# One-hots of a graph kernel in bf16, and another order of the small loads and record stores at its start

## The chip, the cores and the metric

The kernel runs on one core of a Trainium2 chip. The metric is the device time of one execution in microseconds (us). TensorE is called PE, VectorE DVE, ScalarE ACT, GpSimd POOL, SyncE SP.

## The reference, cut to what matters

Four graph layers run over 3125 nodes of 64 features and 53125 edges, which are sorted by destination. Every layer gathers the features of each edge's source and sums them by destination; after each comes a layer norm.

```
src, dst, w        # 53125 edges, dst ascending
L0 (three times):  h = relu((segment_sum(h[src] * w, dst) + h) @ w1 + b1) @ w2 + b2, relu between
L1 (twice):        mean by (dst, edge type) of h[src] @ W_r[type], + root, + residual
L2:                symmetric-normalised segment_sum(h[src], dst), PReLU
L3:                relu(segment_sum(hW[type, src], dst) + h0 @ W_self + bias) + h0
```

The change touches only how the kernel turns the edge list into dense matrices: for L0 a matrix of weights w (float32) and for L2 a matrix of counts (bf16), rows by source, columns by destination. Summation is then a matrix product.

## The kernel before, in words

**The build.** Columns are made in 13 groups (`NDG`) of 256 destinations, a group in 16 units, a unit in 4 tiles of 4 destinations (196 units, 782 tiles; the last group has 4 units). Each partition half (64 slots) of a tile holds the edges of two destinations. For a unit u, `cells` on DVE makes three float32 operations: `cell_hot` (which of 50 cells: 25 source blocks times 2 destinations), `src_hot` (which of 128 rows of the block), and `cell_hot` times the weight. `build` on PE multiplies, per tile and half, the 64x128 `src_hot` by the 64x100 `cell_hot`, into the PSUM pairs of `ring`; in the trace one float32 product is two records, each with its weight load. `evict` on ACT copies a unit in four operations to `dense_w` (float32) and `dense_c` (bf16). Between the builds PE also multiplies the group before (`agg`, four products behind every second unit), with `hidden`, `gin_out` and `turn_out` of the group before that. When a group's evictions are done, SP stores both its matrices to memory (L562, L564). The two hot buffers hold units u and u - 1, so `cells(u)` waits until unit u - 2 is built.

**What feeds it.** Every 128 tiles (32 units) are a batch c, of 7. `count(c)` on DVE compares sampled destinations with three limits per partition, two of which give the row numbers that POOL then uses to gather the batch's edge records (`gather_records`); ACT copies two fields, `take` on DVE makes the third and the degrees, PE turns the three fields (`turn_fields`), ACT keeps them (`keep_fields`), and `cells` reads them. Each engine runs its own list in order; semaphores join the lists.

**The start.** SP loads edges and node features, stores the samples, loads samples 0 and 1, and then issues three record stores in a row (L532: 32, 48 and 48 partitions) and samples 2 and 3. ACT takes the edge weights and then issues 31 loads of weights and biases (L782 to L791) before it copies the transposed features (`turn_x`, L799). PE waits for all 31 at unit 18 (`weights_in`).

**After the build** the kernel runs L0's other two passes from the stored matrices, then the other layers; the change touches none of that.

Of the kernel before, what the change touches and what calls it, by code (L numbers as in the profile page):

```python
# [34 lines left out]
BF16 = mybir.dt.bfloat16  # L35
I32 = mybir.dt.int32
ALU = mybir.AluOpType
# [3 lines left out]
D = 64  # L41
# [7 lines left out]
BLK = 125  # L49
# [24 lines left out]
def bass_gnn(nc, A, out, scratch):  # L74
# [47 lines left out]
    with ExitStack() as ctx:  # L122
# [95 lines left out]
        iota_r = sb("iota_r", [128, 128])  # L218
        iota_q = sb("iota_q", [128, NQ])
# [15 lines left out]
        with ExitStack() as early:  # L235
# [3 lines left out]
            src_hot = under("src_hot", [128, 2, UNIT_TILES, 128])  # L239
            cell_hot = under("cell_hot", [128, 2, UNIT_TILES, 2 * NQ])  # L240
            fields = under("fields", [128, 3, NBATCH * BATCH])
# [262 lines left out]
        def _(sp):  # L504
# [26 lines left out]
            for first, count, done in ((0, 32, "records_begun"), (32, 48, "scratch_out"), (80, 48, "scratch_out")):  # L531
# [3 lines left out]
                  .then_inc(sem(done), 16)  # L535
            load_samples(2)
            load_samples(3)
# [144 lines left out]
        def _(pool):  # L682
# [7 lines left out]
            pool.iota(iota_r[:, :], pattern=[[1, 128]], base=0, channel_multiplier=0,  # L690
                      allow_small_or_imprecise_dtypes=True).then_inc(sem("pool_made"), 1)
            pool.iota(iota_q[:, :], pattern=[[int(FAR), NQ // 2], [1, 2]], base=0, channel_multiplier=0,
# [26 lines left out]
            def gather_records(c):  # L719
# [5 lines left out]
                for h in range(2):  # L725
                    pool.indirect_dma_start(  # L726
                        out=rec_k[:, c % 2, h, :], out_offset=None, in_=rec_d[:, :],
# [48 lines left out]
        def _(act):  # L776
# [4 lines left out]
            for tile, weight in small:  # L781
                act.dma_start(tile[0:weight.shape[0], :], weight).then_inc(sem("weights_in"), 16)  # L782
            for p in GIN:
                act.dma_start(gin_w1[p][D:128, :], A[f"L0_gnn_w{p + 1}1"]).then_inc(sem("weights_in"), 16)
            for tile, bias in cols:
                act.dma_start(tile[:, :], bias.rearrange("(d a) -> d a", a=1)).then_inc(sem("weights_in"), 16)  # L786
            act.dma_start(gcn_b[:, :], A["L2_gnn_b"].rearrange("(a d) -> a d", a=1).to_broadcast([BLK, D]))\
               .then_inc(sem("weights_in"), 16)
            act.dma_start(prelu_a[:, :], A["L2_gnn_prelu_a"].rearrange("(a d) -> a d", a=1)
                          .to_broadcast([BLK, 1])).then_inc(sem("weights_in"), 16)  # L790
            act.dma_start(w8[:, :].rearrange("d (r k) -> d r k", k=D),  # L791
                          A["L3_gnn_W_rel"].rearrange("r d k -> d r k")).then_inc(sem("weights_in"), 16)

            def turn_x(done):

# [1577 lines left out]
```

## Time and profile before

| | us |
|---|---|
| median of 3 runs (lowest to highest) | 2619.72 (2618.47 to 2624.19) |
| the profiled execution | 2616.8 |
| its span | 2615.0 |
| first `cells` begins | 52.9 |
| group 0 evicted, store issued | 85.9 |
| group 11 evicted, store issued | 398.2 |

The page cuts the span into 40 slices of 65.4 us; the build fills the first six. The rest of the time lies behind it and follows when it ends, because SP loads the stored matrices back only after the last store has landed.

### The profile page before, as it was taken

The numbers are of one execution on the slowest core, as the hardware profiler recorded it, in microseconds if no ns is written. First come the engines' busy times: TensorE is split into PE (matmuls) and PEld (weight loads), VectorE is DVE, ScalarE is ACT, GpSimd is POOL, SyncE is SP. The second block draws the span as 40 slices with busy tenths as digits, with TensorE's granted clock in tenths as the row PEclk, the third lists the DMA queues.
The fourth block names the chain that finished last, engine by engine and source line by source line (L and its number), as shares of the span: only waits on it lengthen the run. The fifth ranks groups of instructions, "written<-read, shape, count | busy, mean of one in ns | idle before, by whom it ended". The sixth has DMA issues, their size and how long they took to land.

```text
span 2615.0 us, 32567 instructions
## 1 busy us (share of the span) xinstructions
PE 1774.9 (68%) x10480; PEld 1136.9 (43%) x10480; DVE 1334.9 (51%) x3752; ACT 545.4 (21%) x1672; POOL 1206.5 (46%) x1287
## 2 busy tenths in 40 slices
PE   1888996789896577777764555556578655555554
PEld 1766774455563344444442333333345333333332
DVE  4777774752555455556553455455533233433441
ACT  1555662211442211121120000000012100000000
POOL 1000000000001777777764777777720177777775
PEclk9899998889998788888896777766779766676665
DMA  6444548988699144444444111111126211111111
GB/s 163 174 171 164 211 175 276 393 327 364 225 323 287 38 140 122 122 136 139 122 119 131 27 26 27 26 26 27 26 71 210 89 28 28 28 28 28 28 28 22
DMA packets 128381, 332.96 MB, mean 127 GB/s; under 512 B 75592, under 2 KB 82864, under 8 KB 108093
## 3 DMA queue, kind: packets, MB, share of 16 engines
q1 hardware_dynamic: 84509, 288.72, 31.2%
q0 software_dynamic: 40608, 42.35, 8.2%
q8 instruction: 64, 1.05, 0.2%
q10 hardware_dynamic: 3156, 0.48, 0.1%
q14 instruction: 44, 0.36, 0.0%
HBM read 154.83 MB, written 176.62 MB: 127 GB/s over the span
## 4 chain that ended last, share of the span: by engine, by line
POOL 43%; PE 24%; issue 17%; DVE 8%; DMA 4%; ACTq 1%; SPq 1%; ACT 1%; POOLq 0%; DVEq 0%
POOL msgs L756 43%; PE sum_ps L1254 6%; PE tab_ps L1233 6%; DMA dense_w<-dense_w_d 2%; PE tab_ps L1366 2%; PE sum_ps L1366 1%; PE tab_ps L1482 1%; PE sum_ps L1605 1%; PE tab_ps L1581 1%; ACTq L786 1%; DVE under_mark L1670 1%; PE tab_ps L1583 1%; DVE src_hot L1724 1%; DVE cell_hot L1722 1%; DVE cell_hot L1727 1%
## 5 line engine op out<-in xcount | busy, mean ns | idle before, releaser
L1429 PE MATMUL sum_ps<-hot,msgs 128*64 128x200 f32 x2496 | 730.2, 460 | 502.8 <-DMA msgs<-table_t,rows_now 205.3
L1429 PEld LDWEIGHTS sum_ps<-hot,msgs 128*64 128x64 f32 x2496 | 436.4, 187 | 744.5 <-DMA msgs<-table_t,rows_now 223.6
L756 POOL DMA_INDIRECT msgs<-table_t65a,rows_now x416 | 399.9, 961 | 666.8 <-DMA table_t65a<-table_blk 540.4
L756 POOL DMA_INDIRECT msgs<-table_t,rows_now x416 | 392.7, 944 | 286.1 <-DMA table_t<-table_blk 159.7
L756 POOL DMA_INDIRECT msgs<-table_t65b,rows_now x416 | 392.7, 944 | 158.6 <-issue 125.9
L1983 DVE TENSOR_SCALAR hot<-aux_ps,rel_now,w_now 128x200 f32<-128x200 f32 x832 | 339.9, 474 | 2.7
L1233 PE MATMUL tab_ps<-cell_hot,src_hot 64*128 64x100 f32 x2348 | 222.9, 289 | 40.7 <-DVE cell_hot L1727 40.4
L1233 PEld LDWEIGHTS tab_ps<-cell_hot,src_hot 64*128 64x128 f32 x2348 | 198.2, 198 | 81.3 <-DVE cell_hot L1727 67.3
L1997 DVE TENSOR_TENSOR acc<-acc,sum_ps 64x200 f32 (+1 forms) x78 | 27.5, 353 | 350.7 <-PE sum_ps L1429 344.7
L1254 PE MATMUL sum_ps<-dense_w,x_nm 125*64 125x256 f32 (+1 forms) x1300 | 174.0, 384 | 0.4 <-DVE x_nm L1742 0.4
L1980 DVE TENSOR_SCALAR hot<-aux_ps,rel_now 128x200 f32<-128x200 f32 x416 | 144.9, 416 | 0.9
L726 POOL DMA_INDIRECT rec_k<-records_d,row_idx x14 | 16.7, 1193 | 275.7 <-DVE row_idx L1678 235.7
L1724 DVE TENSOR_TENSOR src_hot<-iota_r,fields 128x512 f32<-128x512 f32 x196 | 133.6, 681 | 0.0
L838 ACT ACTIVATE dense_w<-tab_ps 128x200 f32<-128x200 f32 x294 | 104.3, 355 | 138.1 <-PE tab_ps L1233 136.4
L975 ACT ACTIVATE rows_now<-row 128x16 int32 (+1 forms) x78 | 16.7, 215 | 547.9 <-PE sum_ps L1429 543.9
L2139 DVE COPY table_blk<-tab_ps 125x512 f32<-125x512 f32 x100 | 69.1, 691 | 99.2 <-PE tab_ps L1482 94.4
L1233 PE MATMUL aux_ps<-cell_hot,src_hot 64*128 64x100 f32 x780 | 118.1, 295 | 0.0
L1722 DVE TENSOR_TENSOR cell_hot<-iota_q,fields 128x200 f32<-128x200 f32 x196 | 71.1, 363 | 74.7 <-PE aux_ps L1233 46.1
L1254 PEld LDWEIGHTS sum_ps<-dense_w,x_nm 125*64 125x64 f32 x1300 | 88.7, 139 | 45.8 <-issue 10.9
L1254 PE MATMUL sum_ps<-dense_w,hws_nm 125*64 125x256 f32 (+1 forms) x650 | 88.7, 403 | 26.7 <-DMA dense_w<-dense_w_d 26.7
L838 ACT ACTIVATE dense_c<-tab_ps 128x200 bf16<-128x200 f32 x294 | 103.8, 353 | 0.0
L1233 PEld LDWEIGHTS aux_ps<-cell_hot,src_hot 64*128 64x128 f32 x780 | 101.4, 198 | 0.0
(236 smaller groups left out, 2406.1 us busy)
## 6 DMA issues: line engine op xcount, KB each, us to landing
dense_w<-dense_w_d SPq DMA_DIRECT2D x24, 3200.0 KB, 13.4
dense_w_d<-dense_w SPq DMA_DIRECT2D x12, 3200.0 KB, 10.3
table_t65b<-table_blk SPq DMA_DIRECT2D x25, 924.0 KB
table_t65b<-table_blk SPq DMA_DIRECT2D x25, 896.0 KB
dense_c_d<-dense_c SPq DMA_DIRECT2D x12, 1600.0 KB, 14.4
cnt_in<-dense_c_d SPq DMA_DIRECT2D x12, 1600.0 KB, 7.1
table_t65a<-table_blk SPq DMA_DIRECT2D x13, 924.0 KB
table_t65a<-table_blk SPq DMA_DIRECT2D x13, 896.0 KB
```

The lines of the kernel that those rows point to most:

```text
L756: pool.indirect_dma_start(out=msgs[:, u, j, :], out_offset=None, in_=table[:, :], in_offset=bass.IndirectOffsetOnAxis(ap=rows_now[:, u, j: ...
L838: last = act.activation(place, cells[:, :, kind], ACT.Copy)
L1233: last = pe.matmul(ring[u % 2][h][:, 2 * NQ * t:2 * NQ * (t + 1)], src_hot[half, u % 2, t, :], cell_hot[half, u % 2, t, :])
L1254: last = pe.matmul(sum_ps[m % 2][half, 0:real(g)], turned[p][:, a, :], columns(tile, g, BLK)[:, a, 0:real(g)], start=(a < 2), stop=(a >= N ...
L1366: last = pe.matmul(wide_ring[n % 6][0:BLK, 0:w], x_part[b % 2][:, :], w_part[:, o:o + w], start=(k == 0), stop=(k == 2))
L1429: last = pe.matmul(sum_ps[u][0:D, 0:WIN], msgs[:, u, j, :], hot[:, u, j, :], start=(j == 0), stop=(j == TILE - 1))
L1722: dve.tensor_tensor(plain, iota_q[:, :].unsqueeze(1).to_broadcast([128, n, NQ]), each(1, NQ), ALU.is_equal).then_inc(sem("plain_cells"), 1)
L1724: dve.tensor_tensor(src_hot[:, u % 2, 0:n, :], iota_r[:, :].unsqueeze(1).to_broadcast([128, n, 128]), each(0, 128), ALU.is_equal)
L1980: last = dve.tensor_scalar(hot[:, u, j, :], columns, rel_now[:, u, j:j + 1], None, ALU.is_equal)
L1983: last = dve.tensor_scalar(hot[:, u, j, :], columns, rel_now[:, u, j:j + 1], w_now[:, u, j:j + 1], ALU.is_equal, ALU.mult)
L1997: dve.tensor_tensor(at(acc, base, WIN), at(acc, base, WIN), sum_ps[u][0:D, 0:WIN], ALU.add).then_inc(sem("added"), 1)
L2139: dve.tensor_copy(table_blk[0:BLK, o:o + w], tab_ps[c % 3][0:BLK, 0:w])\
```

## The change

- `src_hot`, `cell_hot`, `fields` and the two counters `iota_r`, `iota_q` become bf16, with the 4 tiles of a unit as innermost dimension (before: the 128 rows or 50 cells). Hot buffers go from 2 to 3, and `cells(u)` waits for unit u - 3.
- The weight is kept as the sum of three bf16 parts: `split_fields` (new, three DVE operations per batch, behind unit 24 of 32). The third operation of `cells` makes 600 elements where it made 200, the others 200 and 512 as before. A tile and half then take three products where it was one: 100 columns (cells, first part), 50 and 50 (second and third part, added on).
- The field that names the cell becomes a number from 1 to 50 (or 0): three more DVE operations in `take`. PE's `turn_fields` waits for the end of `take`, and `turn_out` for the batch's split.
- `count(c)` gives the row numbers after two comparisons. For c = 0 and 1 the third runs behind units 0 and 1.
- SP issues the 31 small loads, between samples 2 and samples 3; ACT issues none. Record stores 2 and 3 wait until the first gather has landed, and that gather reads only the rows of the first store.

```diff
-            src_hot = under("src_hot", [128, 2, UNIT_TILES, 128])
-            cell_hot = under("cell_hot", [128, 2, UNIT_TILES, 2 * NQ])
+            src_hot = under("src_hot", [128, 3, 128, UNIT_TILES], BF16)
+            cell_hot = under("cell_hot", [128, 3, 4 * NQ, UNIT_TILES], BF16)
+            fields = under("fields", [128, 5, NBATCH * BATCH], BF16)
...
+            store_records(0, 32, "records_begun")
+            sp.wait_ge(sem("recs_in", 0), 32)
+            store_records(32, 48, "scratch_out")
+            store_records(80, 48, "scratch_out")
             load_samples(2)
+            for tile, weight in small:
+                sp.dma_start(tile[0:weight.shape[0], :], weight).then_inc(sem("weights_in"), 16)
...
             load_samples(3)
...
-                    for h in range(2):
...
-                        last = pe.matmul(ring[u % 2][h][:, 2 * NQ * t:2 * NQ * (t + 1)],
-                                         src_hot[half, u % 2, t, :], cell_hot[half, u % 2, t, :])
+                    for first, end in ((0, 2), (2, 3), (3, 4)):
+                        for h in range(2):
...
+                            last = pe.matmul(ring[u % 2][h][:, o:o + NQ * (end - first)],
+                                             src_hot[half, u % 3, :, t],
+                                             cell_hot[half, u % 3, NQ * first:NQ * end, t],
+                                             start=(first == 0), stop=(end == 4))
...
+            def split_fields(c):
...
+                dve.tensor_tensor(away[:, 0, :], aux_ps[1][:, 2 * BATCH:3 * BATCH], fields[:, 2, batch],
+                                  ALU.subtract).then_inc(step(), 1)
+                settle()
+                dve.tensor_copy(fields[:, 3, batch], away[:, 0, :]).then_inc(step(), 1)
+                settle()
+                dve.tensor_tensor(fields[:, 4, batch], away[:, 0, :], fields[:, 3, batch], ALU.subtract)\
+                   .then_inc(sem("fields_split"), 1)
...
-                if u >= 2:
-                    dve.wait_ge(sem("built", 0), u - 1)
+                if u >= 3:
+                    dve.wait_ge(sem("built", 0), u - 2)
...
+                dve.tensor_tensor(
+                    cell_hot[:, u % 3, NQ:4 * NQ, 0:n].rearrange("p (k q) t -> p k q t", q=NQ),
+                    plain.unsqueeze(1).to_broadcast([128, 3, NQ, n]),
+                    fields[:, 2:5, first:first + n].unsqueeze(2).to_broadcast([128, 3, NQ, n]), ALU.mult)\
                    .then_inc(sem("cells"), 1)
```

On PE, a tile of unit 0 stood so before (halves alternate between two PSUM banks; the two rows are one tile):

```order
L1233 MATMUL tab_ps0<-cell_hot,src_hot 128x100 [waits s_x_fm_done,s_cells]
L1233 MATMUL tab_ps1<-cell_hot,src_hot 128x100
```

and stands so now:

```order
L1243 MATMUL tab_ps0<-cell_hot,src_hot 128x100 [waits s_x_fm_done,s_cells]
L1243 MATMUL tab_ps1<-cell_hot,src_hot 128x100
L1243 MATMUL tab_ps0<-cell_hot,src_hot 128x50
L1243 MATMUL tab_ps1<-cell_hot,src_hot 128x50
L1243 MATMUL tab_ps0<-cell_hot,src_hot 128x50
L1243 MATMUL tab_ps1<-cell_hot,src_hot 128x50
```

A tile has gone from two products to six, in the same two banks.

On SP, between the first record store and the first matrix store, the list before was:

```order
L532 DMA records_d<-rec_e 1664x1x192 [waits s_w_taken,s_recs_made]
L532 DMA records_d<-rec_e 2496x1x192 x2
L519 DMA smp_b0<-samples_d 128x1536 [waits s_counted]
L519 DMA smp_b1<-samples_d 128x1536 [waits s_counted]
L562 DMA dense_w_d<-dense_w0 128x6400 [waits s_evicted,s_pool_made]
```

and is now (of the 31 small loads the first, a bias, and the last stand here):

```order
L534 DMA records_d<-rec_e 1664x1x192 [waits s_w_taken,s_recs_made]
L534 DMA records_d<-rec_e 2496x1x192 [waits s_recs_in_0]
L534 DMA records_d<-rec_e 2496x1x192
L519 DMA smp_b0<-samples_d 128x1536 [waits s_counted]
L545 DMA gcn_w<-in_L2_gnn_W_dram 64x64
...
L549 DMA b_enc<-in_L3_gnn_b_enc_dram 64x1
...
L554 DMA w8<-in_L3_gnn_W_rel_dram 64x8x64
L519 DMA smp_b1<-samples_d 128x1536 [waits s_counted]
L581 DMA dense_w_d<-dense_w0 128x6400 [waits s_evicted,s_pool_made]
```

The small loads stand behind samples 2 and ahead of samples 3 and of the first matrix store.

On DVE, around units 0 to 2, the list is now (`s_samples_in_0` is the landing of samples 2):

```order
L1750 TENSOR_TENSOR fields<-away,fields 128x128 [waits s_dve_steps]
L1767 TENSOR_TENSOR cell_hot<-iota_q,fields 128x200 [waits s_fields_split,s_x_fm_done]
L1769 TENSOR_TENSOR src_hot<-iota_r,fields 128x512
L1771 TENSOR_TENSOR cell_hot<-cell_hot,fields 128x600 [waits s_plain_cells]
L1684 TENSOR_SCALAR under_mark,found<-smp_b0,below 128x1280 [waits s_dve_steps]
...
L1684 TENSOR_SCALAR under_mark,found<-smp_b0,below 128x1536 [waits s_dve_steps,s_samples_in_0]
```

The third comparison of batch 0 has moved behind unit 0, and samples 2, which SP loads only after it, is needed behind unit 2.

## Rows read from the trace of the kernel before

**Rows 1.** The page, busy tenths and granted PE clock in 40 slices:

```profile
PE   1888996789896577777764555556578655555554
...
PEclk9899998889998788888896777766779766676665
```

**Rows 2.** Timeline of SP: start, duration, line, out<-in; matrix stores of groups 0, 8, 11:

```profile
85.89 0.32 SPq L562 DMA_DIRECT2D dense_w_d<-dense_w  x1
...
318.22 0.32 SPq L562 DMA_DIRECT2D dense_w_d<-dense_w  x1
...
398.18 0.32 SPq L562 DMA_DIRECT2D dense_w_d<-dense_w  x1
```

**Rows 3.** Timelines of SP, ACT, POOL and DVE in the first 62 us:

```profile
13.86 12.81 SPq L532 DMA_DIRECT2D records_d<-rec_e  x3
26.71 13.20 SPq L519 DMA_DIRECT2D smp_b<-samples_d  x2
...
24.33 17.26 ACTq L786 DMA_DIRECT2D gin_b<-in_L_gnn_b_dram  x6
41.62 0.74 ACTq L786 DMA_DIRECT2D rg_b<-in_L_gnn_bias_dram  x1
...
46.22 1.05 ACT L799 ACTIVATE x_fm<-tab_ps 64x500 f32<-64x500 f32 x2 [36.50 <-issue]
...
24.82 1.10 POOL L726 DMA_INDIRECT rec_k<-records_d,row_idx  x1 [19.60 <-DMA records_d<-rec_e]
...
35.20 0.41 DVE L1686 TENSOR_SCALAR field_k<-rec_k,below 128x64 f32<-128x64 f32 x2 [6.70 <-DMA rec_k<-records_d,row_idx]
...
52.91 0.37 DVE L1722 TENSOR_TENSOR cell_hot<-iota_q,fields 128x200 f32<-128x200 f32 x1 [15.77 <-ACT fields L818]
```

**Rows 4.** Chain of waits, a gather's landing far behind the build: start, us, what:

```profile
1123.26 2.44 DMA msgs<-table_t65a,rows_now
```

**Rows 5.** Timeline of PE, 97 to 106 us: two units and their products of the group before:

```profile
96.95 0.35 PE L1233 MATMUL tab_ps<-cell_hot,src_hot 64*128 64x100 f32 x1
...
98.91 1.08 PE L1254 MATMUL sum_ps<-dense_w,x_nm 125*64 125x256 f32 x8
99.93 0.35 PE L1233 MATMUL tab_ps<-cell_hot,src_hot 64*128 64x100 f32 x1
```

**Rows 6.** Timeline of PE elsewhere: 53-column products, bf16 (2056 us), float32 (655 us):

```profile
2057.69 0.19 PE L1581 MATMUL tab_ps<-cnt_in,hws_hi_mid 125*128 125x53 bf16 x1
...
2057.87 0.18 PE L1583 MATMUL tab_ps<-cnt_in,hws_lo 125*128 125x53 bf16 x1
...
655.79 0.44 PE L1254 MATMUL sum_ps<-dense_w,x_nm 125*64 125x53 f32 x8
...
659.52 0.79 PE L1254 MATMUL sum_ps<-dense_w,x_nm 125*64 125x53 f32 x18
```

**Rows 7.** Timeline of DVE, one unit that waits for nothing, and the next:

```profile
319.00 0.37 DVE L1722 TENSOR_TENSOR cell_hot<-iota_q,fields 128x200 f32<-128x200 f32 x1 [0.18 <-PE tab_ps L1233]
319.28 0.68 DVE L1724 TENSOR_TENSOR src_hot<-iota_r,fields 128x512 f32<-128x512 f32 x1
319.88 0.36 DVE L1727 TENSOR_TENSOR cell_hot<-cell_hot,fields 128x200 f32<-128x200 f32 x1
320.16 0.36 DVE L1722 TENSOR_TENSOR cell_hot<-iota_q,fields 128x200 f32<-128x200 f32 x1
```

**Rows 8.** Groups of instructions on DVE: line, operation, shapes, count | busy us, mean ns:

```profile
L1670 DVE TENSOR_SCALAR_CACHE_REDUCE under_mark<-smp_b,below 128x1536 bf16<-128x1536 f32 x12 | 21.7, 1809 | 0.3
...
L1698 DVE TENSOR_TENSOR away<-away,field_k 128x128 f32<-128x128 f32 x7 | 2.0, 292 | 0.2
...
L1692 DVE TENSOR_SCALAR away<-field_k 128x128 f32<-128x128 f32 x7 | 1.6, 227 | 0.2
```

**Rows 9.** Timeline of ACT, two evictions in a row:

```profile
329.07 0.35 ACT L838 ACTIVATE dense_w<-tab_ps 128x200 f32<-128x200 f32 x1 [0.61 <-PE tab_ps L1233]
329.31 0.34 ACT L838 ACTIVATE dense_c<-tab_ps 128x200 bf16<-128x200 f32 x1
```

More of the change, by code:

```diff
@@ L530, in _, with store_records @@
             per = SPAN // ROW
-            for first, count, done in ((0, 32, "records_begun"), (32, 48, "scratch_out"), (80, 48, "scratch_out")):
+            def store_records(first, count, done):
                 sp.dma_start(rec_d[first * per:(first + count) * per, :].rearrange("(p i) n -> p i n", i=per),
@@ L780, in _ @@
                            ACT.Copy).then_inc(sem("w_taken"), 1)
[L781 to L792, printed above, removed]
             def turn_x(done):
@@ L1700, in take @@
                 settle()
+                dve.scalar_tensor_tensor(out=away[:, 1, :], in0=away[:, 1, :], scalar=-2.0 / FAR,
+                                         in1=away[:, 2, :], op0=ALU.mult, op1=ALU.add).then_inc(step(), 1)
                 for h in range(2):
-                    for x in range(2):
-                        last = dve.tensor_scalar(away[:, x, SLOT * h:SLOT * (h + 1)],
+                    for x, tile in ((0, away[:, 0, :]), (1, field_k[:, 1, :])):
+                        last = dve.tensor_scalar(tile[:, SLOT * h:SLOT * (h + 1)],
@@ L1704, in take @@
                                                  away[:, 2, SLOT * h:SLOT * (h + 1)], float(x), 0.0,
                                                  ALU.is_equal, ALU.add, accum_out=degree[:, c, h, x:x + 1])
-                last.then_inc(sem("degrees_made"), 1)
+                last.then_inc(step(), 1)
+                settle()
+                dve.tensor_tensor(away[:, 0, :], away[:, 0, :], field_k[:, 1, :], ALU.add)\
+                   .then_inc(step(), 1)
+                settle()
+                dve.scalar_tensor_tensor(out=field_k[:, 1, :], in0=away[:, 1, :], scalar=1.0,
+                                         in1=away[:, 0, :], op0=ALU.add, op1=ALU.mult)\
+                   .then_inc(sem("degrees_made"), 1)
@@ L1784, in _ @@
                .then_inc(step(), 1)
-            count(1)
+            count_below(1, 0)
+            count_below(1, 1)
+            find_rows(1)
             take(0)
+            split_fields(0)
             dve.wait_ge(sem("x_fm_done"), XBANKS)
@@ L1791, in _ @@
                     cells(u)
+                    if u < 2:
+                        count_below(u, 2)
+                        end_count(u)
                     if g >= 1 and i == 15:
@@ L1800, in _ @@
                         take(c)
+                    if c < NBATCH and u % 32 == 24:
+                        split_fields(c)
             keep_nodes(NDG - 3)
```

90 lines of the change are left out of this document (56 added, 34 removed).

## The prediction

> **What bounds the kernel now.** I read the page's slices first, then the timelines of SP, PE, DVE and ACT inside the build, then the first 62 us.
>
> The build takes the first 400 us, and PE is 90% busy there at a granted clock near 1.0, so 2.4 GHz [rows 1]. SP's matrix stores mark the groups: group 0 is evicted at 85.9 us, group 8 at 318.2, group 11 at 398.2 [rows 2]. The last three take 26.65 us each ((398.2 - 318.2) / 3); the eleven groups 1 to 11 take 312.3 us, 28.4 on average. The difference, 312.3 - 11 x 26.65 = 19 us, lies in the three groups with a full `count`: some 6.4 us each.
>
> Inside a group PE sets the pace. Two units and four products of the group before take 99.93 - 96.95 = 2.98 us, of which the four products take 99.93 - 98.91 = 1.02; a unit's `build` is so (2.98 - 1.02) / 2 = 0.98 us [rows 5]. DVE makes an unhindered unit in 320.16 - 319.00 = 1.16 us [rows 7], and the first row there ends a wait for PE. ACT starts an eviction every 0.24 us [rows 9], four a unit, so just under 1.0 us. All three are close, so whatever makes PE faster is soon limited by the others.
>
> A group on PE is then 16 x 0.98 = 15.7 us of build, 25 products of the group before at 1.02 / 4 = 6.4, and 4.5 us for the rest (`hidden`, `gin_out`, `turn_out`, transposes and waits).
>
> At the start, the first `cells` begins at 52.9 us although its gathered records landed at 35.2: it waits for ACT, whose 31 small loads end only when its copies of x begin at 46.2 [rows 3]. Six of those loads took 17.3 us while the record stores ran, another 0.74 us later [rows 3].
>
> **The change, part by part.**
>
> *Products.* A unit goes from 8 products (16 float32 records) to 24 bf16 ones, each with a 128-column weight load. The nearest rows for such a pair are the 53-column bf16 products with 128-column weights: 8 of them start from 2057.69 to 2057.87, 0.18 / 7 = 25 ns apart [rows 6]. That is a short burst. For a longer one: 18 float32 records of 53 columns end after 0.79 us, 8 after 0.44, so 35 ns more for each [rows 6]. I take 30 ns, hence 24 x 30 = 0.72 us a unit (0.60 to 0.84) for 0.98. The 100-column pairs need more array time than the 50-column ones, but the two halves run beside each other, as the paired records of now do. Reading with a step of four elements has no row; it cannot gain, and a loss is covered by the first rival.
>
> The Trainium skill, "TensorE: Matmul & The Clock Gate", section "Back-to-back issue gap", puts a stream of weight loads and products of 128 columns at about 81 ns each. By that an estimate for a unit is 24 x 81 = 1.94 us, and the kernel would be some 140 us slower than now; the first rival below is this mechanism priced from rows. The rows above, at 25 to 35 ns, disagree for this kind of product, and the measurement decides: 0.01 of that rival's chance.
>
> *One-hots.* DVE's operations have 200, 512 and 600 elements. Between the starts in rows 7 lie 0.28 us for 200 and 0.60 for 512, so 1.03 ns an element and 0.07 us fixed. At that rate a unit takes 0.28 + 0.60 + 0.69 = 1.57 us. At half of it per element it takes 0.17 + 0.34 + 0.38 = 0.89 us. No row has two all-bf16 operands, so these are the ends. I take 0.9: DVE takes 292 ns for 128 elements from two float32 tensors and 227 from one [rows 8]; the difference, 65 ns, is 64 elements at 1.03, so one stream runs at two elements a cycle and two streams at one, 8 bytes read a cycle either way, and two bf16 streams at two elements are again 8 bytes.
>
> The Trainium skill, "VectorE: DVE Perf Modes", section "The perf-mode tier table (the rule you actually need)", gives a two-tensor operation two elements a cycle where all operands are bf16 in SBUF. No run here shows it yet.
>
> *A clean group* then costs 16 x 0.72 = 11.5 for build, 6.4 for products of the group before, and 3.6 of the 4.5 us for the rest, as a third hot buffer takes away part of its waits: 21.5 us for 26.65. DVE needs 16 x 0.9 and under 1 us of other work, ACT 16 x 0.96 and about 1: both below 21.5.
>
> *Count, take, split.* A count is three comparisons of 1.81 us [rows 8], 5.4 us in which DVE makes no one-hots. Three buffers cover about 2 units of PE, so I keep 4 of the 6.4 us, three times: 12 us. Three operations more in `take` and three in `split_fields`, at 0.29 us each [rows 8], are 1.8 us of DVE per batch; PE is covered by units made ahead, and I charge 2 us in all (9 if the cover is gone). `turn_out` waits for a split at most the 0.9 us that one takes, five times, in that sum.
>
> Groups 1 to 11: 11 x 21.5 + 12 + 2 = 250.5 us for 312.3, **62 less**.
>
> *The start.* ACT's edge-weight copy is done before the first record store, which waits for it, is issued at 13.9 [rows 3]. Its copies of x took at most the 6.7 us from 46.2 to 52.9, so they are done by 20.6, hidden by the records. SP's list up to the first record store is unchanged; the gather that waits for it begins at 24.8 as now [rows 3], two issues end near 27.2. Its landing took 8 us behind the later stores and 2.4 us where nothing lies ahead [rows 4]. I take 2.4, as those stores now wait for it: 29.6. Then `take` (an estimate of 2 us for its eleven operations of 0.1 to 0.3, and 0.9 more), turn and keep (1.3 of the 6.7 above, an estimate), split (0.9): the first `cells` at 34.7, 18 us earlier.
>
> But SP's stores 2 and 3 now begin at 29.6 and samples 2 stands behind them. Three stores took 12.8 us to issue and two samples 13.2 [rows 3]; three quarters of the one and half of the other are 16.2, so samples 2 is issued by 46 and lands near 48 (43 to 53). DVE has made units 0 to 2 with two comparisons by 41 and waits for it; the count then ends at 53.5. Thirteen units at 1.1 us and a `take` end group 0 near **69.5 for 85.9, 16 less**. The wait for samples 2 eats what faster units bring here.
>
> *Small loads on SP.* They are issued from 46 on, 31 at 0.65 to 0.74 us [rows 3], 21 us, done near 68. PE wants them at unit 18, near 72: hidden by 4 us. If the twelve bias loads cost 2.9 us each, as six did (17.26 / 6), they end at 94 and PE loses 22 us; that is in the slow end. Samples 3 and the first matrix store, behind them on SP, are wanted later than 72.
>
> *Behind the build* nothing changes; the stores of group 11 and the loads after them move with it.
>
> **Sum.** The profiled execution took 2616.8 us: 2616.8 - 62 - 16 = 2538.8. It lies 2.9 us under the median of the runs, so the forecast is 2541.7, **2542 us**. Fast end: pairs at 25 ns, a group of 18.4 us, 9 for counts, 211 in all (101 less), start 23 less: 2496. Slow end: pairs at 35 ns, 24.2 us a group, 284 in all (28 less), start 14 less, half of the 22 us for late weights on top: 2589.
>
> **The rivals.**
>
> *PE pays per pair, as now: slower.* Today's records of this shape cost 0.98 / 16 = 61 ns each, not 25, and their count goes from 16 to 24. At 55 ns, the paired halves' step of now less the first product's wait, a unit takes 1.32 us, a group 26.65 + 16 x 0.34 = 32.1 and the eleven, with 14 for counts and takes, 367: 55 more, start 14 less: 2617 + 41 + 3 = 2661. It decides from 24 pairs = 0.98 us, 41 ns a pair (45 with the start's gain). For it: the same row halves, shape and weight load. Against it: one such record streams 100 columns of float32, and rows 6 show 25 to 35 ns. Chance 0.09, with a PE clock that falls because of shorter products (a group of some 36 us) 0.13.
>
> *DVE gets no faster.* At one element a cycle a unit takes 1.57 us on DVE, which then sets the pace: 16 x 1.57 + 0.7 = 25.8 a group, and counts, takes and splits add 16 + 19, as nothing covers them: 319 for 312, 7 more; start 9 less: 2615 + 3 = 2618, no change. For it: every two-tensor row of now runs so. Against it: the 8 bytes a cycle above. Chance 0.08.
>
> **How the numbers follow.** Forecast 0.79 (2496 to 2600), DVE at one element 0.08, PE per pair or at a low clock 0.13. The range is 2496 to 2600: the forecast's two ends, the slow one 11 us wider for the whole of the late weights. A measurement of this kernel tells about 0.2%, 5 us, from no change. Faster 0.80 (a little of the second rival), same 0.07, slower 0.13.
>
> **What would show it.** In the profile after: `src_hot` near 0.42 us for 0.68 and the 600-element operation near 0.46; 24 products of a unit in about 0.7 us at a granted clock near 1.0; groups of 21 to 22 us between SP's matrix stores; the first `cells` near 35 us, then a wait of DVE for samples 2 of about 7 us; PE's wait for weights at unit 18 near zero. The forecast is wrong if the groups stay above 26 us, if `src_hot` stays at 0.68, or if SP is still issuing small loads when PE reaches unit 18.

## The result, and the profile after

The changed kernel takes **2592.08 us** (median of 4 runs, 2591.47 to 2597.65) for 2619.9 before: a ratio of 0.9896, interval 0.9878 to 0.9914, so 28 us or 1.0% faster. The forecast was 2542 us, 78 faster. The profiled execution took 2591.47 us, its span is 2589.6.

SP's timeline (columns as in rows 2) shows the start and the groups. It answers rows 2 and 3:

```profile
13.71 18.60 SPq L534 DMA_DIRECT2D records_d<-rec_e  x3
35.27 6.45 SPq L519 DMA_DIRECT2D smp_b<-samples_d  x1
41.77 3.56 SPq L545 DMA_DIRECT2D gcn_w<-in_L_gnn_W_dram  x1
...
64.75 1.20 SPq L554 DMA_DIRECT2D w<-in_L_gnn_W_rel_dram  x1
...
74.91 0.35 SPq L581 DMA_DIRECT2D dense_w_d<-dense_w  x1
...
287.71 0.32 SPq L581 DMA_DIRECT2D dense_w_d<-dense_w  x1
...
363.09 0.32 SPq L581 DMA_DIRECT2D dense_w_d<-dense_w  x1
```

Group 0 ends at 74.9 us, 11.0 earlier. Groups 1 to 11 take 363.1 - 74.9 = 288.2 us for 312.3, 24 less where 62 were forecast; the last three take 25.1 each for 26.65. Group 11 ends 35.1 us earlier, the span only 25.4: some 10 us are given back behind the build.

DVE at the start (timeline; the bracket is the wait before the row):

```profile
32.74 0.26 DVE L1767 TENSOR_TENSOR cell_hot<-iota_q,fields 128x200 bf16<-128x200 bf16 x1
...
51.65 1.81 DVE L1684 TENSOR_SCALAR_CACHE_REDUCE under_mark<-smp_b,below 128x1536 bf16<-128x1536 f32 x1 [12.48 <-DMA smp_b<-samples_d]
...
57.47 0.26 DVE L1767 TENSOR_TENSOR cell_hot<-iota_q,fields 128x200 bf16<-128x200 bf16 x1 [0.22 <-DVE under_mark L1684]
```

The first `cells` begins at 32.7 us where it began at 52.9, but then DVE waits 12.5 us for samples 2 and goes on with unit 3 only at 57.5.

DVE's operations (groups by line and shape, 288 to 338 us: count, busy us and mean ns, idle before):

```profile
L1771 DVE TENSOR_TENSOR cell_hot<-cell_hot,fields 128x600 bf16<-128x600 bf16 x32 | 14.9, 465 | 0.0
L1769 DVE TENSOR_TENSOR src_hot<-iota_r,fields 128x512 bf16<-128x512 bf16 x32 | 13.4, 418 | 0.0
L1767 DVE TENSOR_TENSOR cell_hot<-iota_q,fields 128x200 bf16<-128x200 bf16 x32 | 8.2, 256 | 7.9 <-PE aux_ps L1243 7.4 <-PE tab_ps L1243 0.5
```

A unit takes 0.89 us from start to start. The Trainium skill, "VectorE: DVE Perf Modes", section "The perf-mode tier table (the rule you actually need)", gives two elements a cycle to two-tensor operations on bf16 in SBUF. The trace agrees: 256 ns for 200 elements and 418 for 512 are 0.52 ns an element, half of the 1.03 of float32 in rows 7.

PE's timeline in two places. A block of L1243 rows between two other rows is two units, 48 products, timed from its start to the start of the row behind it:

```profile
314.94 1.98 PE L1266 MATMUL sum_ps<-dense_w,x_nm 125*64 125x256 f32 x8
316.70 1.06 PE L1277 MATMUL post_ps<-both_s,gin_w 128*64 128x256 f32 x2
317.69 0.27 PE L1243 MATMUL tab_ps<-cell_hot,src_hot 64*128 64x100 bf16 x1
...
319.33 0.64 PE L1266 MATMUL sum_ps<-dense_w,x_nm 125*64 125x256 f32 x2
...
348.90 1.08 PE L1266 MATMUL sum_ps<-dense_w,x_nm 125*64 125x256 f32 x8
349.91 0.26 PE L1243 MATMUL tab_ps<-cell_hot,src_hot 64*128 64x100 bf16 x1
...
351.56 0.65 PE L1266 MATMUL sum_ps<-dense_w,x_nm 125*64 125x256 f32 x4
```

And the granted clock there (stretch: its length; PE, PEld, DVE, ACT, POOL busy with counts; PEclk; DMA share; GB/s):

```profile
317.70:319.30 1.60, 1.60 (x49) 1.55 (x48) 0.53 (x3) 0.63 (x3) 0.00 (x0) 0.50 1.19 496
349.90:351.50 1.60, 1.60 (x50) 1.57 (x48) 0.43 (x2) 1.06 (x5) 0.00 (x0) 1.00 0.36 138
314.90:316.70 1.80, 1.80 (x14) 1.00 (x9) 1.34 (x5) 1.03 (x4) 0.00 (x0) 0.50 1.06 455
```

Two units take 1.64 us (0.82 each, 34 ns a product) at either level of the clock, 1.2 or 2.4 GHz (.50 and 1.00 in the rows). Four products of the group before, in float32 (two records each), take 1.01 us at 2.4 GHz (348.90 to 349.91) and 1.76 at 1.2 (314.94 to 316.70).

The page's slices, for rows 1: over the build (here the first 370 us) the granted clock is lower than before the change, not higher.

```profile
PE   2889986898994667777674555655578655555554
...
PEclk6788887999997798889986766666679666666665
```

DVE's waits from 75 to 363 us (what waited, for what: us, times, longest):

```profile
DVE cell_hot L1767 <- PE aux_ps L1243: 35.7, 26, 3.4
DVE hws_nm L1789 <- PE aux_ps L1295: 29.5, 10, 3.9
DVE both_s L1782 <- PE sum_ps L1266: 16.6, 11, 2.7
```

In the kernel before, the second and third (the waits of `keep_nodes` and `top`) took 9.1 and 1.9 us. With faster operations and three hot buffers DVE reaches these two before PE has their input, and loses its lead there. PE's waits in groups 1 to 11 have hardly changed, in sum 28.4 us for 29.7 (the kernel before, then the changed one):

```profile
PE tab_ps L1233 <- DVE cell_hot L1727: 29.7, 40, 4.2
...
PE tab_ps L1243 <- DVE cell_hot L1771: 21.7, 29, 2.7
PE tab_ps L1243 <- ACT dense_c L846: 4.3, 11, 0.4
PE tab_ps L1243 <- issue: 2.4, 2, 1.7
```

### The profile page after: what moved, and what is told of

It is laid out like the page before. It is cut to its first block, busy times and chain, and to the rows that moved or that the text cites. A ratio compares the mean times of both kernels' runs of the same rounds, so it can differ in the third digit from the quotient of the medians.

```text
span 2589.6 us, 35751 instructions
## 1 busy us (share of the span) xinstructions
PE 1754.5 (68%) x12044; PEld 1102.8 (43%) x12044; DVE 1286.0 (50%) x3794; ACT 542.7 (21%) x1672; POOL 1204.6 (47%) x1287
## 4 chain that ended last, share of the span: by engine, by line
POOL 43%; PE 22%; issue 17%; DVE 8%; DMA 7%; ACT 2%; SPq 1%; POOLq 0%; ACTq 0%; DVEq 0%
POOL msgs L776 43%; PE sum_ps L1266 7%; PE tab_ps L1243 4%; DMA table_t65a<-table_two 2%; DMA dense_w<-dense_w_d 2%; PE tab_ps L1495 1%; PE tab_ps L1379 1%; PE sum_ps L1618 1%; PE tab_ps L1594 1%; PE sum_ps L1379 1%; PE tab_ps L1596 1%; DVE under_mark L1684 1%; DVE cell_hot L1771 1%; SPq L636 1%; PE sum_ps L1442 1%
## 5 line engine op out<-in xcount | busy, mean ns | idle before, releaser
L1243 PE MATMUL tab_ps<-cell_hot,src_hot 64*128 64x50 bf16 (+1 forms) x3522 | 176.6, 241 | 56.4 <-DVE cell_hot L1771 48.3
L1243 PEld LDWEIGHTS tab_ps<-cell_hot,src_hot 64*128 64x128 bf16 x3522 | 155.2, 117 | 98.2 <-DVE cell_hot L1771 71.8
L1266 PE MATMUL sum_ps<-dense_w,x_nm 125*64 125x256 f32 (+1 forms) x1300 | 188.0, 409 | 0.4 <-DVE x_nm L1789 0.4
L745 POOL DMA_INDIRECT rec_k<-records_d,row_idx x14 | 13.5, 964 | 247.4 <-DVE row_idx L1691 204.4
L1074 ACT ACTIVATE table_blk<-tab_ps 125x512 f32<-125x512 f32 (+1 forms) x125 | 65.2, 523 | 162.3 <-PE tab_ps L1495 156.5
L1526 PE MATMUL post_ps<-in_blk,root 64*64 64x125 f32 x100 | 24.5, 333 | 109.6 <-DVE in_blk L2200 109.6
L1243 PE MATMUL aux_ps<-cell_hot,src_hot 64*128 64x50 bf16 (+1 forms) x1170 | 92.2, 241 | 0.0
L1771 DVE TENSOR_TENSOR cell_hot<-cell_hot,fields 128x600 bf16<-128x600 bf16 x196 | 91.0, 464 | 0.0
## 6 DMA issues: line engine op xcount, KB each, us to landing
dense_w<-dense_w_d SPq DMA_DIRECT2D x24, 3200.0 KB, 13.1
```

The costliest lines, as they stand in the source:

```text
L1074: act.activation(table_blk[0:BLK, o:o + w], tab_ps[c % 3][0:BLK, 0:w], ACT.Copy)\
L1243: last = pe.matmul(ring[u % 2][h][:, o:o + NQ * (end - first)], src_hot[half, u % 3, :, t], cell_hot[half, u % 3, NQ * first:NQ * end, t], ...
L1266: last = pe.matmul(sum_ps[m % 2][half, 0:real(g)], turned[p][:, a, :], columns(tile, g, BLK)[:, a, 0:real(g)], start=(a < 2), stop=(a >= N ...
L1771: dve.tensor_tensor(cell_hot[:, u % 3, NQ:4 * NQ, 0:n].rearrange("p (k q) t -> p k q t", q=NQ), plain.unsqueeze(1).to_broadcast([128, 3, N ...
```

## The experiments

Ratios are to runs of the kernel before on the same chip. "Clean" groups are those without a full `count` (group 8 holds a shorter one).

**The two halves of the change.** `start_only` puts the new start alone into the kernel before (float32 one-hots); `hots_only` takes the same lines out of the changed one.

```diff
+            sp.wait_ge(sem("recs_in", 0), 32)
+            store_records(32, 48, "scratch_out")
+            store_records(80, 48, "scratch_out")
             load_samples(2)
+            for tile, weight in small:
+                sp.dma_start(tile[0:weight.shape[0], :], weight).then_inc(sem("weights_in"), 16)
...
-            count(0)
+            count_below(0, 0)
+            count_below(0, 1)
+            find_rows(0)
```

> The kernel before with the change's start alone (small loads and samples on SP, stores 2 and 3 behind the first gather, row numbers from two counts); float32 one-hots, two buffers and the old products stay. Theory 1, the start's gain does not hang on the one-hots: the first cells begin near 33 us as in the changed kernel, DVE waits for samples 2 until about 52 us, 13 units of 1.16 us and a take follow, group 0 is evicted near 75 us instead of 85.9, and the groups behind it keep their length (clean 26.65 us). Build 11 us shorter; if nothing is lost behind the build 2606 to 2610 us. Rival 2, what is lost behind the build (10 of 35 us in the changed kernel) belongs to this part (stores, loads and dinv on SP's queue): then the time is within 3 us of 2620 though the build is 11 us shorter.

> The changed kernel with the old start (small loads on ACT, three record stores at once, full counts ahead); bf16 one-hots, 24 products a unit, three buffers. Theory 1: first cells near 53 us as before, group 0 evicted at 77 to 82 us, groups 1 to 11 as in the changed kernel, 288 us for 312; build 28 to 32 us shorter with a loss behind it of 5 to 10: 2595 to 2605 us. Rival 2, the groups of the changed kernel are slow because its small loads and samples on SP collide with the build: groups 1 to 11 shorter than 280 us here.

`start_only`: 0.9967 (0.9951 to 0.9984), 2617.4 us. Group 0 ends at 81.6 us, 4 earlier, not 11: units of float32 go on from about the same time (58.1 us for 57.5) and are slower. In its profile even these 4 us are gone at group 11 (398.6 us): clean groups keep 26.6 us, but groups 4 and 6, each with a count, take 34.3 and 37.0 for 32.7 and 33.5. `hots_only`: 0.9892 (0.9871 to 0.9913), 2596.5 us. Group 0 ends at 80.4 us, groups 1 to 11 take 290.9 (288.2 in the changed kernel), so the small loads on SP do not disturb the groups. The new start is worth 5.5 us of group 0 on top of the one-hots, too little to tell in the total (0.9892 for 0.9896).

**What a product costs.** In `contiguous` both operands are read side by side, in `contig_weights` (the first pair of lines only) the weights alone; the data of different tiles get mixed.

```diff
-  src_hot[half, u % 3, :, t],
+  src_hot[half, u % 3, 32 * t:32 * (t + 1), :].rearrange("p e t -> p (e t)"),
-  cell_hot[half, u % 3, NQ * first:NQ * end, t],
+  cell_hot[half, u % 3, :, :].rearrange("p q t -> p (q t)")[:, 4 * NQ * t + NQ * first:4 * NQ * t + NQ * end],
```

> The changed kernel with the operands of its 24 products a unit read without a step: 128 and 50 or 100 neighbouring values where the changed kernel takes every fourth (so the products mix tiles, and the matrices are not the wanted ones); number, shape and order of products stay. Theory 1, the step of four elements makes a product dear: at full clock a unit in a row falls from 0.82 us (34 ns a product) to 0.72 or less, clean groups 1.6 us shorter or more, total 2570 to 2578. Theory 2, products cost the same with or without a step, and 30 ns was too low for pairs with 64-row halves in two banks: 0.82 us again, total within 4 us of 2592.

> The changed kernel with only the weights of its products (128 values of src_hot) read side by side; the moving operand (50 or 100 values of cell_hot) keeps its step of four elements (so the products mix tiles, and the matrices are not the wanted ones). Two units in a row take 0.88 us at full clock when both operands lie side by side and 1.64 when both are stepped. Theory 1, the weight load pays for the step: 0.9 to 1.1 us here. Theory 2, the moving operand pays: 1.5 to 1.64 us here. The time follows: 2578 to 2586 by the first, within 4 us of 2590 by the second.

PE's timeline of `contiguous`, from the start of two units to the next row behind them, and then the same of `contig_weights`:

```profile
333.74 0.21 PE L1243 MATMUL tab_ps<-cell_hot,src_hot 64*128 64x100 bf16 x1
...
334.63 0.44 PE L1268 MATMUL sum_ps<-dense_w,x_nm 125*64 125x256 f32 x2
```

```profile
344.12 0.27 PE L1243 MATMUL tab_ps<-cell_hot,src_hot 64*128 64x100 bf16 x1
...
345.70 0.44 PE L1267 MATMUL sum_ps<-dense_w,x_nm 125*64 125x256 f32 x2
```

0.89 us side by side at a granted clock of 1.00 (18 ns a product), 1.58 with the moving operand stepped, 1.64 with both. At that clock the step of four elements nearly doubles a product, and it is the moving operand that pays. The totals move little, 0.9846 (0.9821 to 0.9871) and 0.9868 (0.9844 to 0.9891): in `contiguous` PE's waits for `cell_hot` from 95 to 330 us grow to 40.8 us, from 19.2 in the changed kernel run beside it, and another 13.5 us, for 1.0, stand at "issue", with nothing in the profile that PE waits for.

`pairs` reads both operands side by side without mixing tiles: one-hots tile by tile, every field stored twice side by side, so that DVE's innermost dimension is two neighbouring values.

```diff
-  fields[:, k, first:first + n].unsqueeze(1).to_broadcast([128, width, n])
+  fields[:, u // 32 % 2, k, first:first + n, :].unsqueeze(2).to_broadcast([128, n, width // 2, 2])
```

> The changed kernel with one-hots stored tile by tile, so that PE reads both operands without a step, and the fields stored twice side by side, so that DVE's innermost dimension is two neighbouring bf16 values in all three operands (fields of a batch in two buffers). Theory 1: DVE still runs two elements a cycle (src_hot 0.42 us, a unit 0.89 us) and two units of PE take 0.88 us: the time is that of the run with side-by-side operands, 2578 to 2586 us, DVE's pace and its waits then bind. Rival 2, DVE falls back to one element a cycle with such an innermost dimension (src_hot 0.6 to 0.68 us, a unit 1.4 to 1.57): DVE sets 25 to 26 us a group and the time is 2595 to 2620.

Theory 1: 2577.5 us, 0.9845 (0.9821 to 0.9869). DVE's operations of `pairs` take as long as above. Two units take PE 0.88 us at a clock of 1.00; where it is .50 they take 1.45 us, 30 ns a product (the second block: two units, the row behind them, and the stretch with its clock):

```profile
L1789 DVE TENSOR_TENSOR cell_hot<-cell_hot,parts 128x600 bf16<-128x600 bf16 x35 | 16.2, 463 | 0.0
L1785 DVE TENSOR_TENSOR src_hot<-iota_r,fields 128x512 bf16<-128x512 bf16 x35 | 14.6, 417 | 0.0
```

```profile
300.62 0.26 PE L1253 MATMUL tab_ps<-cell_hot,src_hot 64*128 64x100 bf16 x1
...
302.07 1.08 PE L1278 MATMUL sum_ps<-dense_w,x_nm 125*64 125x256 f32 x8
...
300.70:302.00 1.30, 1.30 (x48) 1.30 (x48) 0.39 (x2) 0.50 (x3) 0.00 (x0) 0.50 0.00 0
```

So only stepped products take the same at either level of the clock. Without the step they follow it, and the step costs 16 ns at 2.4 GHz and 4 at 1.2.

**Waits and the clock.** `light_dve` cuts DVE's third operation to 200 elements (the lower weight parts are left out, and PE reads the first part three times).

```diff
-  cell_hot[:, u % 3, NQ:4 * NQ, 0:n].rearrange("p (k q) t -> p k q t", q=NQ),
-  plain.unsqueeze(1).to_broadcast([128, 3, NQ, n]),
-  fields[:, 2:5, first:first + n].unsqueeze(2).to_broadcast([128, 3, NQ, n]), ALU.mult)
+  cell_hot[:, u % 3, NQ:2 * NQ, 0:n], plain, each(2, NQ), ALU.mult)
```

> The changed kernel with the 600-element one-hot operation cut to its first 200 elements; PE's 24 products a unit stay, and read the first weight part three times (so the two lower parts of the weights are not in the sums). DVE's unit falls from 0.89 to about 0.68 us, under PE's 0.77 at full clock. Theory 1, clock: PE runs out of one-hots at the group ends, idles, and its granted clock falls to 1.2 GHz for some us; with DVE ahead the clock stays near 1.0 in the clean groups, and these take 21.5 to 22.5 us instead of 25.1; total 2555 to 2570 us. Theory 2, price: the group is long because the products themselves are dear; then the clean groups stay within 0.7 us of 25.1 and the time within 8 us of 2592. Theory 3, the short bf16 products themselves let the clock fall, waits or not: no idle time of PE, clock still .87 to .93, groups 24 to 25.

No theory's number in full: 2580.5 us, 0.9833 (0.9814 to 0.9853), clean groups 24.1 to 25.2 us, clock .93 in most. A faster DVE alone does not bring theory 1's groups. It still waits at `keep_nodes` (9.4 us in three groups), while PE waits only 4.4 us there: PE's own work fills most of a group. Clock and groups look like theory 3, that short products lower the clock by themselves; `even`, `warm` and `moved` below rule it out, with the same products at 1.00.

`nodes_late` moves one line (the first pair). `even` moves it too, spreads the products of the group before over units 1 to 15, and moves `top` from unit 15 to unit 3 of the next group, with `hidden` and its followers behind it.

```diff
-  if g >= 2 and i == 9:
+  if g >= 2 and i == 13:
       keep_nodes(g - 2)
...
-  if g >= 1 and i >= 2 and i % 2 == 0:
-      agg(g - 1, 4 * (i // 2 - 1), min(NB, 4 * (i // 2)))
+  if 1 <= g < NDG - 1 and i:
+      agg(g - 1, 25 * (i - 1) // 15, 25 * i // 15)
```

> The changed kernel with keep_nodes behind unit 13 of a group instead of unit 9. In the changed kernel DVE waits there 2.8 us a group for PE's turn_out of unit 8, loses its lead, and PE then takes 2.41 us for two units that take 1.64 elsewhere. Theory 1, the rest of a group that I took too low is this coupling: clean groups 0.7 to 1.0 us shorter, total 2580 to 2586. Theory 2, PE's own work and its clock set the group: no change, within 4 us of 2592.

> The changed kernel with the 25 products of the group before spread over units 1 to 15 of a group (1 or 2 each) instead of 4 behind every second unit from 2 to 12; top, bottom, hidden, gin_out, turn_out and keep_nodes move a few units later, so that no engine waits for them at the group's end. Theory 1, clock: PE no longer has four units in a row with nothing but one-hot products, where it empties DVE's lead; idle time of PE and low clock go: clean groups 21.5 to 23 us, total 2555 to 2575. Theory 2, price: PE's work in a group is the same, groups within 0.7 us of 25.1, total 2584 to 2594. Theory 3, bf16 products lower the clock by themselves: clock as now or lower in all of the group, no gain.

`nodes_late`: the last four groups take 24.2 to 24.7 us for 25.3 to 25.4 in `after_again` (the changed kernel beside it), as theory 1 has it; the total, 0.9874 (0.9857 to 0.9892), does not tell it from the changed kernel (0.9875). `even`: 2593.8 us, 0.9888 (0.9866 to 0.991), no gain, though from 280 to 353 us PE waits for DVE nowhere and the clock is full:

```profile
312.90:336.70 23.80, 23.61 (x447) 16.01 (x444) 18.25 (x67) 17.96 (x70) 0.00 (x0) 1.00 0.50 209
336.70:362.00 25.30, 24.12 (x451) 16.36 (x449) 16.80 (x54) 17.97 (x69) 0.00 (x0) 1.00 0.48 198
```

Its PE timeline shows a reason:

```profile
318.98 0.26 PE L1243 MATMUL tab_ps<-cell_hot,src_hot 64*128 64x100 bf16 x1
...
319.84 0.65 PE L1266 MATMUL sum_ps<-dense_w,x_nm 125*64 125x256 f32 x4
320.43 0.94 PE L1243 MATMUL tab_ps<-cell_hot,src_hot 64*128 64x100 bf16 x24
```

A lone unit takes 0.86 us where a unit in a row takes 0.82, two float32 products 0.59 where half a block of four takes 0.51: a change there and back costs about 0.1 us, and `even` makes fifteen a group for seven.

`warm` adds work where PE runs dry, at the ends of the groups:

```diff
+  if u >= UPG and u % UPG in (14, 15, 0, 1):
+      pe.matmul(ring[u % 2][0][0:D, 0:256], x_nm[:, 0, :], x_nm[:, 0:4, :].rearrange("p b d -> p (b d)"))
   pe.wait_ge(sem("cells"), u + 1)
```

> The changed kernel with one float32 product of 256 columns more in each of units 14, 15, 0 and 1 of groups 1 to 12, issued ahead of the wait for DVE's one-hots into a bank that the unit then overwrites. It adds work to PE (4 x 0.25 us a group, and switches between kinds of products) and takes nothing away. Theory 1, PE's granted clock falls because PE runs dry there: with the filler the clean groups stay at or near 1.00 and take 23.5 to 24.8 us instead of 25.1 to 25.4, although there is more work; total 2575 to 2588. Theory 2, the clock falls whatever PE does: clean groups 26 us, total 2595 to 2603.

```profile
343.50:368.30 24.80, 24.20 (x459) 17.56 (x457) 16.12 (x55) 17.57 (x69) 0.00 (x0) 1.00 0.48 201
```

The clock is 1.00 in every clean group from 131 us on (.86 to .93 in `after_again`), and these take 24.7 to 25.2 us for 25.3 to 25.6, with four products (1.0 us) more each: theory 1 on the clock. The total is theory 2's, 2597.0 us, 0.9918 (0.9903 to 0.9932), for another reason: group 1 takes 26.2 us for 24.2, and groups 2, 4 and 8, each with a `count`, 30.2, 30.2 and 28.1 for 29.1, 29.3 and 25.4. In group 2 PE waits 3.5 us at once for DVE (2.6 in `after_again`), in group 8 it stands 2.0 us at "issue".

**The counts.** `count_spread` moves the later counts from unit 2 of a batch to units 15, 18 and 21, a comparison at each, the row numbers at 18.

```diff
-  if c + 1 < NBATCH and u % 32 == 2:
-      count(c + 1)
+  if c + 1 < NBATCH and u % 32 in (15, 18, 21):
+      count_below(c + 1, (u % 32 - 15) // 3)
```

> The changed kernel with the later counts moved: the three comparisons and the row numbers of batch c+1 at units 15, 18 and 21 of a batch instead of all together behind unit 2. Two theories of what holds the start and the three long groups. Theory 1: it is DVE's place in its own order. Samples 2 are then wanted at unit 15 and not at unit 2, DVE no longer waits 12 us for them, and a single comparison of 1.8 us is covered by the three hot buffers: group 0 is evicted near 60 us instead of 74.9, groups 2, 4 and 6 take 25 to 26 us instead of 28.4 to 29.1; build 24 us shorter, total 2565 to 2572 us. Theory 2: the small loads bind instead, SP is done with them only at 66 us, and the clock stays low in group 0: group 0 near 70 us, total 2580 to 2585.

2575.6 us, between the two theories, 0.9817 (0.9801 to 0.9832), 0.6% below the changed kernel beside it. DVE's wait for samples 2 is gone, and groups 2, 4 and 6 take 25.3, 24.3 and 25.8 us; groups 3, 5 and 7, to which two of the comparisons went, take 26.7 or 26.8, about 1.3 more than before the move. Group 0 ends at 69.6, theory 2's number: DVE now waits 4.7 us for the second gather's records, and the granted clock is .50 to the end of the group. `moved` joins it with the moves of `even`, the products of the group before in five blocks of five.

```diff
-  if g >= 1 and i >= 2 and i % 2 == 0:
-      agg(g - 1, 4 * (i // 2 - 1), min(NB, 4 * (i // 2)))
+  if 1 <= g < NDG - 1 and i and i % 3 == 0:
+      agg(g - 1, 5 * (i // 3 - 1), 5 * (i // 3))
```

> The changed kernel with its layout, but with DVE's waits for PE taken out of its lead: top, bottom and hidden of a group move into the next group's units 0 to 4, keep_nodes to unit 13, the 25 products of the group before stand in five blocks of five behind units 3, 6, 9, 12 and 15, and the later counts are spread over units 15, 18 and 21. Products stay at 34 ns. Theory 1, waits cost 2 us of a clean group and the clock that they take away another 1.5: clean groups 21.5 to 22.5 us, group 0 at 70, total 2545 to 2558. Theory 2, PE pays for each change between kinds of products what it gains in waits: clean groups 24 to 25, total 2570 to 2576.

Theory 2: 2575.7 us, 0.982 (0.9801 to 0.9839). Groups 1, 3 and 5 take 27.2, 28.8 and 29.9 us, longer than in `count_spread`; the last four take 24.0 us each at a clock of 1.00:

```profile
304.10:328.10 24.00, 22.31 (x441) 17.07 (x440) 18.04 (x67) 17.50 (x69) 0.00 (x0) 1.00 0.49 207
```

PE is busy 22.3 of these 24.0 us, and most of the rest is its wait for ACT's evictions (3.9 us in four groups) and for DVE (1.7). So with stepped operands PE's own work alone is above 21.5 us.

**Behind the build.** `after_again` and `before_again` are the two kernels once more; `padded` gives the tiles behind `iota_r` and `iota_q` their old addresses.

```diff
+  spare_r = sb("spare_r", [128, 128])
+  spare_q = sb("spare_q", [128, NQ])
   below = sb("below", [128, NBATCH, 3])
```

> The changed kernel once more, as the others of this comparison see it. Theory 1, the 10 us given back behind the build are partly chance of one profiled execution: the stretch from the first to the last store of the 65-type table (152.8 us in the kernel before, 156.8 in the changed one, 156 to 160 in four others) comes out between 152 and 160 again. Rival 2: it is 156.8 within 0.5 us, so a property of the kernel. Time 2588 to 2600 us either way.

> The kernel before once more, for a second profiled execution. In the first one the stretch from the last group's store to the first store of the 65-type table took 270.2 us and the stretch from the first to the last of these stores 152.8; in nine profiles with bf16 one-hots they are 271.3 to 273.7 and 154.4 to 160.9. Theory 1, chance of one execution: the second stretch comes out at 155 to 160 here too, so that the changed kernel gives back little that belongs to it. Theory 2, the change itself slows what follows: 270 and 152 to 153 again.

> The changed kernel with two unused tiles of the size of the old iota_r and iota_q (712 bytes a partition) where these stood, so that the tiles behind them begin at the addresses of the kernel before. Theory 1, addresses play no part in what is lost behind the build: the two stretches stay at 271 to 274 and 154 to 161 us, total within 4 us of the changed kernel, 2586 to 2594. Theory 2, the shift of 712 bytes costs the 3 us of the first stretch: 270 to 270.5 us there, total 2583 to 2588.

Ratios: 0.9875 (0.9857 to 0.9893), 0.9997 (0.9976 to 1.0019), 0.9879 (0.9855 to 0.9902). From the SP timelines of the profiles, in us ("the last of them" is the last timeline row of these stores):

| | before | again | changed | again | padded |
|---|---|---|---|---|---|
| store of group 11 | 398.2 | 398.6 | 363.1 | 364.4 | 365.9 |
| to the store of group 12 | 6.0 | 6.0 | 6.6 | 6.5 | 6.4 |
| to the first store of the 65-type table | 270.2 | 269.9 | 272.8 | 271.3 | 271.3 |
| to the last of them | 152.8 | 155.6 | 156.8 | 158.5 | 154.6 |
| to the end of the span | 1787.8 | 1789.3 | 1790.4 | 1788.8 | 1790.2 |

So the old addresses do not bring the lost time back. The first pair of profiles gives back 9.7 us, the second 4.3 (34.2 earlier at group 11, 29.9 at the end). The table's stores took 152.8 us in the first profile of before, 155.6 in the second, and 158.4 in `start_only`, whose one-hots are float32: that part lies within what single executions differ by. About 2 us repeat in the stretch to the first table store (269.9 to 270.5 in the three float32 profiles, 271.3 and more in all with bf16). Their cause stays open.

**Both cures together.** `pairs_moved` is `pairs` with the moves of `moved`; `best` also moves PE's wait for the small loads from unit 18 to unit 24.

```diff
-  if g == 1 and i == 2:
+  if g == 1 and i == 8:
       pe.wait_ge(sem("weights_in"), WEIGHTS)
```

> Both together: side-by-side operands with doubled fields, and the moved steps. At full clock PE's work is 16 x 0.44 + 6.4 + 2 = 15.5 us a group, DVE's 16 x 0.89 + 1.5 = 15.8, ACT's 16 x 0.97 + 1 = 16.5. Theory 1, ACT and DVE bind and the clock mostly holds: groups of 17 to 20 us, total 2500 to 2535. Rival 2, with so little work PE's clock stays at 1.2 GHz for half of the time: groups 20 to 23, total 2530 to 2565. Rival 3, DVE at one element a cycle: above 2580.

> The fastest kernel so far (operands side by side, moved steps) with one step more: PE's wait for the small loads and the first use of a weight move from unit 18 to unit 24, since group 0 now ends at 67 us and PE waited 5.5 us at unit 18 for the last small load. Expected: that wait gone, group 1 about 21 us instead of 22.6 to 24, total 3 to 6 us below 2550, 2544 to 2547. Rival: SP's loads hold DVE's samples or PE's clock, and nothing is gained.

`pairs_moved`: **2550.0 us, 0.9732 (0.9713 to 0.9751)**, faster than both kernels; rival 2's number, though the clock is .92 to 1.00 from 137 us on. From there a group takes 20.8 to 24.7 us. PE's waits from the store of group 0 to that of group 11:

```profile
PE tab_ps L1253 <- DVE cell_hot L1791: 20.3, 32, 1.7
PE tab_ps L1253 <- ACT dense_c L850: 16.0, 25, 0.9
PE tab_ps L1253 <- issue: 12.0, 7, 2.3
PE post_ps L1329 <- DMA w<-in_L_gnn_W_rel_dram: 5.5, 1, 5.5
```

DVE and ACT hold PE up by turns. Why a group takes 20.8 to 24.7 us, where the work of each engine was put at 15.5 to 16.5, these waits explain only in part. The last row is the wait for the small loads that the earlier end of group 0 uncovers; `best` takes it away (group 1 in 16.2 us for 22.6), group 2 gives 3 of the 6 back, and the total, 2549.2 us, 0.9727 (0.9707 to 0.9747), cannot be told from `pairs_moved`.

## Why the forecast was wrong

The direction held, the size did not: 28 us instead of 78. That 2592 lies in the range (2496 to 2600) is luck: the slow end holds 22 us for late weights, for which PE never waited, and without them it is 2578. The two ends also rest on groups of 18.4 and 24.2 us, where pairs at 25 and 35 ns with the forecast's other terms give 19.6 and 23.4. By its own steps:

- **One-hots on DVE: right.** 0.89 us a unit for 0.9; 418 and 465 ns for 0.42 and 0.46 us. The rate read out of rows 8 held.
- **Products: the first step that failed.** 0.82 us a unit for 0.72, 34 ns for 30. The rows it leaned on, 25 to 35 ns [rows 6], belong to operands that lie side by side, at a clock of 1.00; "reading with a step of four elements has no row" was seen, and the price was left to the first rival. At that clock a product of this kind costs 18 ns side by side, and the step of the moving operand adds most of the other 16. That is 16 x 0.10 = 1.6 us a group, 18 us in eleven.
- **A clean group: the second.** The group from 316.70 to 342.28 us (25.6 us) holds 13.1 us of build, 7.7 of products of the group before for the forecast's 6.4, 1.7 of `hidden` and its followers, and 3.1 of waits and switches between kinds of products. What was left out is the clock, which had a chance only as a rival "because of shorter products". It falls where PE runs dry at a group's end; with work put there it stays at 1.00 (`warm`). It costs nothing in the one-hot products. But in this group one block of four products takes 1.76 us and one 1.22 for 1.02, and the first two products of `hidden` 0.99 for the 0.53 that they take at 1.00: 1.4 us a group, some 15 in eleven. The 3.6 us for the rest were too low as well: without the low clock 4.3. They counted on the third buffer for 0.9 us less of waits, and PE's waits have hardly changed (28.4 us for 29.7).
- **Count, take and split: right.** Groups 2, 4 and 6 take 28.4 to 29.1 us, 3 to 4 above 25.1; 4 were charged. The odd groups, which hold a split, are no longer than 8 and 10, which hold a take.
- **The start: right but for one landing.** The gather began at 23.4 us (forecast 24.8), the first `cells` at 32.7 (34.7). Samples 2 were issued by 41.7 us but landed at 51.6 (48, at most 53): record stores 2 and 3, ahead of them, had themselves landed only at 49.6, when POOL's second gather, which waits for them, began. So DVE's wait was 12.5 us for 7, its count ended at 57.2 for 53.5, the units behind took 1.7 us more, and group 0 ended at 74.9 for 69.5, 5 us worse.
- **Small loads: right.** Issued from 41.8 to 66.0 us, and PE did not wait for them.
- **Behind the build: "nothing changes" failed** for about 2 us that repeat; the rest of what the first pair of profiles gives back is within the spread of single executions.
- **The rivals.** PE at 55 ns a pair: no; the 34 lie below its 41 ns, from which PE gains nothing. The Trainium skill, "TensorE: Matmul & The Clock Gate", section "Back-to-back issue gap", gives about 81 ns for a weight load and product of 128 columns, by which 24 are an estimate of 1.94 us a unit. Here, with 50 and 100 columns and 64 rows, 0.82 us were measured, and the measurement decides. (By the first rival's own sum a unit of 1.94 us would make the kernel 150 us slower, not the 140 put down.) DVE at one element: no. A low clock: in part, as above, but not because of shorter products, which run at 1.00 in `warm` and `moved`; the rival's group of 36 us assumed that every product slows with it.

Of the 62 us of the groups 38 are missing: price took 18, the clock some 15, and waits and switches about the 5 that are left.

## What to carry to other kernels

A layout that gives one engine its fast mode can cost the next engine as much: price the reader's step as well as the writer's. Here a doubled small operand (two equal neighbours as the innermost dimension) served both. When an engine off the path gets faster and gains a buffer, look for the places in its list where it will now arrive too early: by waiting there it loses the lead that the buffer bought. And where an engine runs dry, look at its clock: what it costs depends on which of the work behind follows the clock.

## What the runs showed that was not expected

- With a stepped moving operand, 48 products take 1.64 us at a granted clock of .50 and of 1.00; float32 products (1.76 and 1.01 us for four) and one-hot products side by side (1.45 and 0.88 us for 48) follow the clock.
- Operands side by side, at 1.00: 24 products of 50 or 100 columns with 24 weight loads of 128 columns in 0.44 us, 18 ns each.
- A change between one-hot and float32 products costs PE about 0.1 us there and back.
- In `pairs_moved` PE stands 12.0 us in groups 1 to 11 at "issue" before one-hot products, up to 2.3 us at once, with nothing in the profile that it waits for (in `contiguous` 13.5 from 95 to 330 us). With two such idles before other products there are nine over 0.4 us, 14.2 us in all. Each begins within 1.6 us behind a packet of the instruction queue (q8 on the page), and these come some 6.7 us apart. Loading of instructions is a likely cause, but no run tests it.
